# Two-layer attention kernel: layer norms in two halves, scaled by ScalarE and VectorE, with two loads moved

## The edit

Statistics, root and scaling of a layer norm are each done in two halves of 4 blocks. VectorE signals after each half of the statistics. GpSimd makes the root of each half, and for the first half also `shift` = (0 - mean) x root. ScalarE scales the first 4 blocks (`scale x + shift`), VectorE the other 4, and who waits for a scaled batch waits for both. GpSimd's roots move to the place of the scaling step in the order, one step later than before in the middle and last stages; the first stage has no root step any more. The load of group 0 of layer 0 has an entry of its own ahead of the last steps of the first stage, and groups 1 and 2 follow when that stage is through.

```diff
-            for g in range(entry[1] * NGRP, entry[1] * NGRP + NG - 1):
-                load(sp, g)
+            load(sp, entry[1])
...
     def stats(self, dve, b, src):
-        at = self.norms.stats_no[self.which, b]
-        for t in range(QT):
-            last = dve.bn_stats(self.bst[:, b, t, :], src[:, t * P:(t + 1) * P])
-        last.then_inc(self.norms.stats_in, 1)
-        dve.wait_ge(self.norms.stats_in, at)
-        for t in range(QT):
-            last = dve.bn_aggr(self.mv[:, b, t, :], self.bst[:, b, t, :])
-        last.then_inc(self.norms.mean_var, 1)
+        at = 2 * self.norms.stats_no[self.which, b] - 1
+        for half, tiles in self.halves():
+            for t in tiles:
+                last = dve.bn_stats(self.bst[:, b, t, :], src[:, t * P:(t + 1) * P])
+            last.then_inc(self.norms.stats_in, 1)
+            dve.wait_ge(self.norms.stats_in, at + half)
+            for t in tiles:
+                last = dve.bn_aggr(self.mv[:, b, t, :], self.bst[:, b, t, :])
+            last.then_inc(self.norms.mean_var, 1)
...
     def root(self, pool, b):
...
+        for half, tiles in self.halves():
+            of = slice(tiles[0], tiles[-1] + 1)
+            pool.wait_ge(self.norms.mean_var, made + half)
+            pool.tensor_tensor(self.ve[:, b, of], self.mv[:, b, of, 1], self.norms.eps[:, of], ALU.add)\
+                .then_inc(self.norms.eps_added, 1)
+            if half == 0:
+                pool.tensor_tensor(self.minus[:, b, of], self.norms.zero[:, of], self.mv[:, b, of, 0], ALU.subtract)\
+                    .then_inc(self.norms.eps_added, 1)
+            pool.wait_ge(self.norms.eps_added, 3 * (at + 1) // 2 - 1 + half)
+            pool.tensor_tensor(self.rs[:, b, of], self.ve[:, b, of], self.norms.neg_half[:, of], ALU.pow)\
+                .then_inc(self.norms.rooted, 1)
+            if half:
+                continue
+            pool.wait_ge(self.norms.rooted, at)
+            pool.tensor_tensor(self.shift[:, b, of], self.minus[:, b, of], self.rs[:, b, of], ALU.mult)\
+                .then_inc(self.norms.shifted, 1)
+
+    def scale(self, act, b, src, dst):
+        at = 2 * self.norms.root_no[self.which, b] - 1
+        act.wait_ge(self.norms.shifted, (at + 1) // 2)
+        for t in self.halves()[0][1]:
+            last = act.activation(dst[:, t * P:(t + 1) * P], src[:, t * P:(t + 1) * P], ACT.Identity,
+                                  bias=self.shift[:, b, t:t + 1], scale=self.rs[:, b, t:t + 1])
+        last.then_inc(self.norms.scaled, 1)
+
+    def scale_rest(self, dve, b, src, dst):
+        dve.wait_ge(self.norms.rooted, 2 * self.norms.root_no[self.which, b])
+        for t in self.halves()[1][1]:
             last = dve.tensor_scalar(dst[:, t * P:(t + 1) * P], src[:, t * P:(t + 1) * P], self.mv[:, b, t, 0:1],
                                      self.rs[:, b, t:t + 1], ALU.subtract, ALU.mult)
-        last.then_inc(self.norms.scaled, 1)
+        last.then_inc(self.norms.scaled_too, 1)
...
-FIRST_STEPS = ["norm", "root", "scale", "turn", "q", "k", "v"]
+FIRST_STEPS = ["norm", "scale", "turn", "q", "k", "v"]
...
-        elif name == "turn_out":
+        elif name == "scale1":
             ln1.root(pool, b)
-        elif name == "turn_xs":
+        elif name == "scale2":
             ln2.root(pool, b)
...
-        out.append((at - 3.5, 1, 0, ("load", 0)))
+        out += [(len(FIRST_STEPS) - 1, 1, 0, ("load", 0)), (at - 0.9, 1, 0, ("load", 1)), (at - 0.8, 1, 0, ("load", 2))]
...
-        out.append((free - 0.5, 1, 0, ("load", 1)))
+        out += [(free - 0.5, 1, n, ("load", NGRP + n)) for n in range(NG - 1)]
```

More of the change, by code:

```diff
@@ L213, in sync @@
                 sp.wait_ge(handed.ones_set, NG)
-            else:
+            elif entry[1] == NGRP:
                 sp.wait_ge(keyed, u.end[0])
-            for g in range(entry[1] * NGRP, entry[1] * NGRP + NG - 1):
-                load(sp, g)
+            load(sp, entry[1])
         elif entry[0] == "key":
@@ L257, in gpsimd @@
         if entry[0] == "load":
-            values(pool, entry[1] * NGRP)
+            if entry[1] % NGRP == 0:
+                values(pool, entry[1])
         elif entry[0] == "split":
@@ L457, with __init__ @@
              ("mid", "lin"): 4, ("last", "norm5"): 5, ("last", "norm6"): 6}
-    ROOTS = {("first", "root"): 0, ("mid", "turn_out"): 1, ("mid", "turn_xs"): 2, ("mid", ("down", 3)): 3,
-             ("mid", "lin"): 4, ("last", "norm5"): 5, ("last", "norm6"): 6}
     SCALES = {("first", "scale"): 0, ("mid", "scale1"): 1, ("mid", "scale2"): 2, ("mid", "scale3"): 3,
               ("mid", "scale4"): 4, ("last", "scale5"): 5, ("last", "scale6"): 6}
-    def __init__(self, ctx, nc, roots, order):
+    def __init__(self, ctx, nc, consts, order):
         sem = stage_semaphores(nc, ctx, "n")
-        self.eps, self.neg_half = roots
-        self.stats_in, self.mean_var, self.eps_added, self.rooted, self.scaled = (
-            sem(n) for n in ("stats_in", "mean_var", "eps_added", "rooted", "scaled"))
+        self.eps, self.neg_half, self.zero = consts
+        self.stats_in, self.mean_var, self.eps_added, self.rooted, self.shifted, self.scaled, self.scaled_too = (
+            sem(n) for n in ("stats_in", "mean_var", "eps_added", "rooted", "shifted", "scaled", "scaled_too"))
         def count(table):
@@ L471, in count @@
             return {x: n + 1 for n, x in enumerate(mine)}
-        self.stats_no, self.root_no, self.scale_no = count(self.STATS), count(self.ROOTS), count(self.SCALES)
+        self.stats_no, self.scale_no = count(self.STATS), count(self.SCALES)
+        self.root_no = self.scale_no
 class RowNorm:
@@ L484, in __init__, with halves @@
         self.bst, self.mv = sb("bst", [P, B, QT, 6]), sb("mv", [P, B, QT, 2])
-        self.ve, self.rs = sb("ve", [P, B, QT]), sb("rs", [P, B, QT])
+        self.ve, self.minus = sb("ve", [P, B, QT]), sb("minus", [P, B, QT])
+        self.rs, self.shift = sb("rs", [P, B, QT]), sb("shift", [P, B, QT])
+    def halves(self):
+        return [(half, range(half * QT // 2, (half + 1) * QT // 2)) for half in range(2)]
     def stats(self, dve, b, src):
-        at = self.norms.stats_no[self.which, b]
@@ L489, in stats @@
-        for t in range(QT):
-            last = dve.bn_stats(self.bst[:, b, t, :], src[:, t * P:(t + 1) * P])
-        last.then_inc(self.norms.stats_in, 1)
-        dve.wait_ge(self.norms.stats_in, at)
-        for t in range(QT):
-            last = dve.bn_aggr(self.mv[:, b, t, :], self.bst[:, b, t, :])
-        last.then_inc(self.norms.mean_var, 1)
-    def root(self, pool, b):
[L498 to L504, removed]
@@ L506, in scale @@
-    def scale(self, dve, b, src, dst):
-        dve.wait_ge(self.norms.rooted, self.norms.root_no[self.which, b])
-        for t in range(QT):
+        at = 2 * self.norms.stats_no[self.which, b] - 1
[7 more added lines that the diff above has]
+            last.then_inc(self.norms.mean_var, 1)
@@ new lines, in root @@
+    def root(self, pool, b):
+        at = 2 * self.norms.root_no[self.which, b] - 1
+        made = 2 * self.norms.stats_no[self.which, b] - 1
+        for half, tiles in self.halves():
[14 more added lines that the diff above has]
+                .then_inc(self.norms.shifted, 1)
@@ L509, in scale @@
             last = dve.tensor_scalar(dst[:, t * P:(t + 1) * P], src[:, t * P:(t + 1) * P], self.mv[:, b, t, 0:1],
                                      self.rs[:, b, t:t + 1], ALU.subtract, ALU.mult)
-        last.then_inc(self.norms.scaled, 1)
+        last.then_inc(self.norms.scaled_too, 1)
     def wait_scaled(self, eng, b):
         eng.wait_ge(self.norms.scaled, self.norms.scale_no[self.which, b])
+        eng.wait_ge(self.norms.scaled_too, self.norms.scale_no[self.which, b])
 def turn_batch(pe, bank, src, ident):
@@ L581, in gpsimd @@
     def gpsimd(pool, name, b):
-        if name == "root":
+        if name == "scale":
             ln.root(pool, b)
     def scalar(act, name, b):
-        if name == "turn":
+        if name == "scale":
+            ln.scale(act, b, x[b], n_tm[b])
+        elif name == "turn":
             if b == 0:
@@ L617, in vector @@
         elif name == "scale":
-            ln.scale(dve, b, x[b], n_tm[b])
+            ln.scale_rest(dve, b, x[b], n_tm[b])
         elif name == "q":
@@ L710, in gpsimd @@
             pool.tensor_tensor(xx[b], xx[b], x1[b], ALU.add).then_inc(xx_ready, 1)
-        elif name == ("down", 3):
+        elif name == "scale3":
             ln3.root(pool, b)
-        elif name == "lin":
+        elif name == "scale4":
             ln4.root(pool, b)
@@ L726, in scalar @@
             act.activation(cT[b], bank[b], ACT.Identity, bias=C("bo0")).then_inc(cT_ready, 1)
+        elif name == "scale1":
+            ln1.scale(act, b, x1[b], n_tm[b])
         elif name == "turn1":
@@ L741, in scalar @@
                 act.activation(bank[b], cx[b], ACT.Copy).then_inc(refilled[b % 2], 1)
+        elif name == "scale2":
```

(47 more changed lines are left out.)

## The program it belongs to

```python
def _layernorm(x, axis=-1, eps=1e-05):
    m = jnp.mean(x, axis=axis, keepdims=True)
    v = jnp.var(x, axis=axis, keepdims=True)
    return (x - m) / jnp.sqrt(v + eps)

def _forward(x, ...):                           # layer 0
    q, k, v = heads(_ln(x) @ qkv_w + qkv_b)     # 16 heads of 8
    attn = softmax(causal(q @ k.T / sqrt(8))) @ v @ out_w + out_b
    x = x + attn
    xs, vs = _ln(x), 0
    for _ in range(8):
        u = tanh(attn @ w_ctx + xs @ w_x + b_inl)
        vs = vs + 0.1 * (u - xs - vs)
        xs = xs + 0.1 * vs
    x = x + xs
    return x + gelu(_ln(x) @ ff_w1 + ff_b1) @ ff_w2 + ff_b2

x = _layernorm(x + _forward(x, ...))
x = _layernorm(x + linear(x))
x = _layernorm(x + attention1(x))               # layer 1, no causal mask
x = _layernorm(x + ffn1(x))
```

## The kernel as it stood

| what | before |
|---|---|
| median of 3 runs | 1545.38 us (1542.64 to 1546.74) |
| profiled execution: its time, its span | 1544.8 us, 1543.1 us |
| PE busy | 1372.7 us (89%) |
| DVE busy | 1280.2 us (83%) |
| ACT busy | 1040.2 us (67%) |
| POOL busy | 256.8 us (17%) |
| chain that ended last, by engine | PE 60%, DVE 27%, ACT 5%, issue 3%, POOL 3% |

### Profiler output for the unedited kernel

The page is one execution under the profiler, slowest core; times in us unless marked ns, Lnnn a source line. Parts: engine busy times, 40 slices in busy tenths (PEclk is TensorE's granted clock), DMA queues, the critical chain, the costliest instruction groups (busy, mean ns, idle before and its releaser), DMA issues.

```text
span 1543.1 us, 31828 instructions
## 1 busy us (share of the span) xinstructions
PE 1372.7 (89%) x13016; PEld 569.7 (37%) x13016; DVE 1280.2 (83%) x1827; ACT 1040.2 (67%) x1127; POOL 256.8 (17%) x511
## 2 busy tenths in 40 slices
PE   5689999999998768787769999999999999999976
PEld 3333434344343234455522323332333322333455
DVE  7988888888885386987889999999999999997264
ACT  3167777777776547553148888888888888887631
POOL 4021322223232131322100000000000000001141
PEclk9689999999999989999879999999999999999998
DMA  4610010101000000012120000000000000000001
GB/s 151 189 42 27 28 41 24 45 24 45 23 4 3 0 1 0 1 44 86 56 62 23 23 18 15 17 22 23 23 23 23 23 23 23 3 3 3 1 14 42
DMA packets 38994, 47.89 MB, mean 31 GB/s; under 512 B 11072, under 2 KB 20160, under 8 KB 38720
## 3 DMA queue, kind: packets, MB, share of 16 engines
q1 hardware_dynamic: 38416, 45.31, 9.8%
q10 hardware_dynamic: 432, 0.53, 0.1%
HBM read 30.22 MB, written 15.47 MB: 30 GB/s over the span
## 4 chain that ended last, share of the span: by engine, by line
PE 60%; DVE 27%; ACT 5%; issue 3%; POOL 3%; DMA 1%; SPq 0%; POOLq 0%; ACTq 0%; DVEq 0%
PE ps L426 22%; DVE l_negp L324 15%; PE ps L404 12%; PE ps L383 12%; PE ps L527 6%; ACT shared L296 3%; DVE n_bst L490 2%; PE ps L443 2%; PE ps L389 2%; PE ps L520 2%; POOL n_rs L503 2%; PE ps L1001 1%; DVE shared L509 1%; DVE n_mv L494 1%; PE ps L535 1%
## 5 line engine op out<-in xcount | busy, mean ns | idle before, releaser
L324 DVE TENSOR_REDUCE l_negp<-ps 128x2 f32<-128x1024 f32 (+2 forms) x832 | 952.9, 1180 | 75.9 <-PE ps L389 36.9
L296 ACT ACTIVATE shared<-ps 128x1024 f32<-128x1024 f32 (+1 forms) x832 | 821.2, 992 | 200.1 <-PE ps L404 171.5
L426 PE MATMUL ps<-shared,l_vs 128*32 128x256 f32 (+3 forms) x6648 | 514.0, 385 | 8.2 <-POOL shared L280 7.4
L383 PE MATMUL ps<-Ks,Qs 48*128 48x512 bf16 (+3 forms) x1792 | 329.1, 368 | 41.6 <-DVE l_negp L324 24.9
L404 PE MATMUL ps<-Qs,Ks 51*128 51x512 bf16 (+3 forms) x1792 | 320.6, 366 | 20.2 <-DVE l_negp L324 9.2
L404 PEld LDWEIGHTS ps<-Qs,Ks 51*128 51x128 bf16 x1792 | 81.1, 93 | 324.4 <-issue 157.4
L426 PEld LDWEIGHTS ps<-shared,l_vs 128*32 128x32 f32 x6648 | 134.7, 108 | 175.8 <-issue 141.0
L383 PEld LDWEIGHTS ps<-Ks,Qs 48*128 48x128 bf16 x1792 | 87.3, 93 | 196.0 <-ACT shared L296 91.1
L280 POOL TENSOR_SCALAR_AFFINE_SELECT shared<-shared 128x512 f32<-128x512 f32 x128 | 81.9, 642 | 317.5 <-ACT shared L296 317.4
L265 POOL CAST l_parts<-l_negm 128x16 bf16<-128x16 f32 x64 | 12.7, 198 | 443.9 <-DVE l_negm L329 440.9
L389 PE MATMUL ps<-mask,id 64*128 64x128 bf16 x1024 | 68.8, 222 | 0.0
(11 more groups left out here) (151 smaller groups left out, 1074.1 us busy)
## 6 DMA issues: line engine op xcount, KB each, us to landing
Qs<-scr_q SPq DMA_DIRECT2D x128, 64.0 KB
Ks<-scr_k SPq DMA_DIRECT2D x64, 96.0 KB
Qs<-scr_q SPq DMA_DIRECT2D x128, 32.0 KB
Ks<-scr_k SPq DMA_DIRECT2D x64, 64.0 KB
scr_q<-own SPq DMA_DIRECT2D x4, 768.0 KB, 3.6
scr_q<-shared SPq DMA_DIRECT2D x4, 768.0 KB, 3.6
scr_k<-own SPq DMA_DIRECT2D x4, 768.0 KB, 4.7
scr_k<-shared SPq DMA_DIRECT2D x4, 768.0 KB, 4.3
```

Source lines behind the costliest of these rows:

```text
L296: act.activation(dst, src, ACT.Exp, scale=SCALE).then_inc(exped, 1)
L324: dve.tensor_reduce(dst, src, AX_X, ALU.max, negate=True).then_inc(reduced, 1)
L383: last = pe.matmul(outs[par], Qs[s][r:r + MROW, h2, qt * P:(qt + 1) * P], Ks[s][r:r + MROW, h2, at:at + w], start=True, stop=True)
L426: last = pe.matmul(pv_ps[q % 2][32 * h:32 * h + 32, a:a + wide], vs[g % 2][:, kt, h, :], pT[m % PRING][:, h, a:a + wide], start=m == u.fir ...
```

## A guess before measuring

The prediction took VectorE as the middle stage's fullest engine, alternating with PE on the chain. Gains of 4 (start), 10 (middle) and 4 us (last) sum to 18, from 1545 to 1527 us, range 1508 to 1545.

## Timing with the edit

Run time went down by 1.1%.

The changed kernel took 1526.91 us (median of 4 runs, 1524.79 to 1535.25), the kernel before 1546.06 us beside it: a ratio of 0.9891, with a 95% interval of 0.9872 to 0.9909; that is 19 us less by the medians, about 17 by the ratio. The profiled execution took 1526.45 us, its span is 1524.7 us. The page's busy times after: VectorE lost 31 us, ScalarE gained 41, GpSimd 21.

The account below looks back on a forecast made before the run.

Parts of the forecast that it names:

- 4 us at the start: First stage: group 0's load leaves earlier and VectorE is relieved; 2 to 6 us, taken as 4.
- 10 in the middle stage: Middle stage: 16 norms take four scalings each, 21.6 us in all, off VectorE; half counted, about 10 us.
- 4 in the last stage: Last stage: 4 us counted as gain.
- VectorE's relief: Middle-stage norms: four scalings of 0.338 us leave VectorE, 1.35 us per norm; ScalarE has room for them.
- 42.5 had been estimated: First stage: group 0's load can leave once the first batch's parts are in DRAM, near 42.5 us.
- about 2 us left for each norm: Norm latency: about 2 us gained if a 4-column power costs half; nearly nothing if it costs the same as 8.
- The way to slower: Norms: GpSimd's six operations stretch beside busy VectorE, 9.6 us against 3.7; time near 1555 us; chance of slower 0.14.

## Review

### Why the prediction was right, and what in it was off

The prediction said 1527 us and the measurement 1526.9. Its sum had three terms: 4 us at the start, from the earlier load and a relieved VectorE; 10 in the middle stage, from four scalings of each norm taken off VectorE; and 4 in the last stage, from shorter norms. The traces show 4.8, 11.7 and 2.1 us (with the attention of layer 1, which took 0.3 us more, 18.4 us of span). Two terms came out near their size, the last at about half, and the errors cancelled. That the total met the median within 0.1 us is luck: the changed kernel's own four runs lie 10 us apart. The reasons given for the terms held only in part.

**Main cause.** The gain comes mainly from making the first half's root on GpSimd while VectorE is still at the second half of the statistics. With the statistics taken whole again and nothing else undone, the kernel took 1542.5 us, 0.9996 of the time before: 15.6 of the 19 us between the medians were gone. The trace shows the mechanism. Before, the root was ready 4.3 us after a norm's first statistics where nothing disturbed it. In 7 of the 16 norms of the middle stage it was ready only after 6.1 to 6.2 us, because it began when VectorE had gone on to scan operations of another batch, which read two tensors from SBUF; beside them GpSimd's addition took 1.09 us instead of 0.20 and its power 2.63 instead of 1.65. With the halves, the first half's addition took 0.20 us beside the statistics, which read one tensor, and its power 1.02 us, and the first root was ready after 2.8 us in 15 of the 16 norms. So the first root escapes the contention as well as running earlier; the shift (0.73 us instead of 0.20) and the second power (1.87 instead of 1.01) still meet it. From the first statistics to the last scaling the seven disturbed norms became 8.6 us shorter in sum, the other nine 5.4 (the division of the scalings included). How much of the gain in time belongs to the escape and how much to the earlier start was not separated.

The 15.6 us are what the overlap is worth to a kernel that also pays for the extra operations of the halves. With statistics and roots both whole, and the scalings still divided, the kernel took 1535.5 us: halving as a whole is worth 8.6 us on top of the rest.

The Trainium skill, SBUF — State Buffer, section "Who interferes with whom", has the rule: an operation of VectorE with two inputs in SBUF contends with one of GpSimd that reads SBUF, and the later one waits for the earlier to end. The trace agrees where VectorE's operation came first: 0.20 us beside the statistics, 1.09 beside a scan operation of 1.20. It does not where GpSimd's power came first: in all seven norms a scan operation began 0.44 us before that power ended and took 1.19 us, no more than usual. Why is open.

**The middle stage: right size, wrong share.** The prediction took the 10 us from VectorE's relief, four scalings of 0.34 us for each of 16 norms, half of it counted. What was measured does not carry that as the main term. With VectorE scaling all eight blocks, so that it had no relief at all, the kernel still took 1531.3 us, 4.4 us more than changed, which the intervals do not resolve (0.9890 to 0.9919 against 0.9872 to 0.9909). With whole statistics and roots and the scalings divided, it took 8.6 us more than changed. With only the loads and the roots moved, and no halves and no division, it took 1540.3 us; from there the halves alone are worth 9.0 us and the division alone 4.8 by the medians (about 11 and 7 by the ratios to the kernel before). The step that was wrong is the one that left the overlap of root and statistics out of the middle stage and counted it only in the latency of the last.

How these two share the middle stage is less sure than how they share the total. In the traces, counted from the kernel with only the loads and the roots moved, the halves alone shortened the middle stage (layer 0's attention with it) by 3.9 us and the division alone by nothing, both together by 9.9; but the granted clock differs there. In the stretch from the ninth to the sixteenth norm it was at 2.4 GHz throughout in the changed kernel, with PE busy for 73.5 us, and part of the time at 1.2 GHz with statistics and roots whole (mean 0.93), with PE busy for 79.5 us. One profile each cannot say how much of those 6 us belongs to the edit. The kernel before (mean 0.98, PE busy for 75.3 us) and the one with only the statistics whole (0.96, 76.8 us) stand between, so part of the 11.7 us of the middle stage may be the clock's as well. A difference in clock does not account for the main result: at the same mean granted clock over the whole run, 0.962, the changed kernel took 1527.4 us and the one with whole statistics 1542.1 us, one run each.

**The start: right size, the reason only in part.** The prediction gave it to the earlier load and to VectorE's relief, and left out the step that the first stage lost. In the traces the moved loads alone brought the first weighing of values in layer 0's attention forward by 2.3 us; moving the roots to the scaling step alone, which takes the root step out of the first stage, by as much; both together by 4.0. In time the loads alone brought 0.6 us, which isn't resolved (0.9978 to 1.0008), the moved roots of all stages 3.5. The first load left at 39.88 us, where 42.5 had been estimated. With the change VectorE's first reduction follows its last work of the first stage without a gap; but the loads of the next two head groups then stand ahead of the store of the row maxima in SyncE's order until 66.5 us, and of the 5.4 us by which the first reduction came forward, 4.8 reached the first weighing.

**The latency and the last stage.** The prediction had about 2 us left for each norm if a power of 4 columns cost half of one of 8, and nearly nothing if it cost as much. It costs 1.007 against 1.650 us, in between, and an undisturbed norm of the last stage fell from 6.5 to 5.5 us. So the term of the last stage was too large: it gained 2.1 us where 4 were counted. There the division works against the halves: with all scalings on VectorE the last stage took 123.8 us in its trace, 2.6 less than with the change. An undisturbed norm takes 5.5 us either way; the difference lies in two of the eight norms, in which ScalarE came late to its share. In the fifth, the shift was there at 1474.33 us, but ScalarE, which follows its program in order, first did two activations (1474.26 and 1476.99) and between them waited 1.62 us for TensorE's matmuls; its four scalings began at 1478.00. That norm took 8.38 us, against 5.47 with all scalings on VectorE.

**The way to slower** was seen: six operations of GpSimd, all stretched. Its price does not come out of its own figures: the 3.7 us given for six unstretched operations are two whole roots of 1.855 us, where the prediction itself counts 4.1 for six; and 3 us in half of the 28 norms would be 42 us, and still 24 in half of the middle stage's 16, not the 10 that lead to 1555. It did not happen: in the seven norms beside scan operations the first two additions and the first power run beside the statistics or begin there, and only the shift and the second power are stretched (in one norm the second addition too, to 1.18 us). With the statistics alone taken whole a milder form of it shows: there all six operations fall behind the statistics, the first addition and the first power are stretched (1.09 and 1.87 us), and the kernel is back at its old time, though not slower.

### What to carry to other kernels

When a small operation on GpSimd stands between two pieces of VectorE's work, look at what VectorE does meanwhile. Here GpSimd's small operations kept their length beside the statistics, which read one tensor, and were stretched behind scan operations that read two tensors from SBUF. One tensor is not safe as such: VectorE's scalings, which read one tensor from SBUF and a mean and a factor for each row, were held up for 2.3 us by a large addition of GpSimd. Splitting a stage in halves pays by what it lets overlap; with the same pieces and no overlap, the extra operations cost all that was gained. A forecast can hit the total with a wrong share, so undo one part at a time before the reason is carried on.

### What the runs showed of the hardware

- GpSimd's power on 128 partitions took 1.650 us for 8 columns and 1.007 us for 4, its additions 0.20 us for either: an estimate of 0.16 us a column and 0.36 fixed.
- VectorE's scaling is held up by GpSimd too: beside an addition of 2.34 us, eight scalings took 4.15 us instead of 2.1, and four took 3.13 instead of 1.1, the first of them about 2.3 us. ScalarE's four took 1.65 us with and without such an addition beside them; with statistics and roots whole the addition ran all the while (541.52 to 543.87, the scalings from 541.61).
- An operation of VectorE like the scan's, but with one of its two inputs in PSUM, did not stretch GpSimd's: beside one from 659.14 to 660.33 us in the kernel before, an addition from 659.30 kept its 0.20 us and a power from 659.59 took 1.64.
- The time of an unchanged program goes with TensorE's granted clock: of the four runs of the changed kernel, those with a mean granted clock of 0.962 to 0.966 took 1524.8 to 1527.4 us, the one with 0.955 took 1535.3. Differences of a few us between single executions therefore say little; medians of several runs say more.
